# Gathering edge tiles in groups of eight halves, with the membership products between two row products

**Trace summary.** How to read it: one execution, slowest core, us unless ns; L and a number is a source line. 1 busy time by engine, 2 the same in 40 slices (tenths; PEclk the granted TensorE clock), 3 DMA queues, 4 the chain that set the end, 5 groups by cost and what they waited for, 6 DMA issues and landing times. The chain is left out here.

```text
span 3129.0 us, 46533 instructions
## 1 busy us (share of the span) xinstructions
PE 2379.4 (76%) x10229; PEld 1620.9 (52%) x10230; DVE 1761.2 (56%) x6232; ACT 1228.7 (39%) x3908; POOL 1126.8 (36%) x1101
## 2 busy tenths in 40 slices
PE   0115888882888878888788887800699999999998
PEld 0113444441666555656565565600476767776775
DVE  7775444443788888888888876830122222222222
ACT  6001223230666666666666663200233333333332
POOL 0000000003777777777777770047111111111111
PEclk9999999895788899898988987955799999999999
DMA  3000111116434443434434455748112221212221
GB/s 148 0 0 18 61 62 63 63 61 207 105 106 105 105 105 105 106 104 106 106 105 105 106 95 118 231 155 272 45 30 32 30 32 30 32 30 32 31 32 25
DMA packets 156692, 258.73 MB, mean 83 GB/s; under 512 B 28097, under 2 KB 109122, under 8 KB 155766
## 3 DMA queue, kind: packets, MB, share of 16 engines
q0 software_dynamic: 62592, 143.11, 20.2%
q1 hardware_dynamic: 93942, 113.93, 11.8%
HBM read 183.18 MB, written 73.75 MB: 82 GB/s over the span
## 5 line engine op out<-in xcount | busy, mean ns | idle before, releaser
L745 POOL DMA_INDIRECT arena<-table,arena x880 | 862.9, 981 | 1015.4 <-DVE arena L826 747.7
L772 PE MATMUL psum<-arena 128*128 128x257 f32 x1760 | 642.7, 471 | 186.0 <-DVE arena L867 162.4
L772 PEld LDWEIGHTS psum<-arena 128*128 128x128 f32 x1760 | 319.5, 218 | 418.5 <-issue 303.8
L1262 PE MATMUL psum<-arena 128*128 x1696 | 534.8, 458 | 1.3 <-ACT arena L1337 0.7
L867 DVE SCALAR_TENSOR_TENSOR arena<-arena,psum 128x257 f32 x880 | 423.2, 481 | 105.1 <-issue 73.7
L1364 DVE TENSOR_TENSOR arena<-psum,arena 128x341 f32<-128x341 f32 x212 | 109.0, 514 | 640.9 <-ACT arena L1319 454.0
L1395 POOL DMA_INDIRECT out<-arena x106 | 164.8, 1554 | 755.7 <-ACT arena L1345 748.0
L1262 PEld LDWEIGHTS psum<-arena 128*128 128x128 f32 x1696 | 306.0, 190 | 162.6 <-issue 38.5
L795 ACT ACTIVATE arena<-arena 128x128 f32<-128x128 bf16 x880 | 281.0, 390 | 226.6 <-DVE arena L881 226.1
L1295 PE MATMUL psum<-arena 128*128 x1272 | 312.8, 388 | 1.1 <-ACT arena L1327 1.1
L808 ACT ACTIVATE arena<-arena 128x128 f32<-128x128 bf16 x880 | 281.1, 390 | 7.1
(11 more groups left out here) (316 smaller groups left out, 3148.0 us busy)
## 6 DMA issues: line engine op xcount, KB each, us to landing
arena<-table,arena POOLq DMA_INDIRECT x880, 2.8
expert_in<-arena SPq DMA_DIRECT2D x1, 13674.0 KB
arena<-expert_in SPq DMA_DIRECT2D x106, 129.0 KB, 2.1
mix_inputs<-arena SPq DMA_DIRECT2D x100, 128.0 KB, 2.0
arena<-mix_inputs SPq DMA_DIRECT2D x50, 256.0 KB, 3.0
arena<-xn SPq DMA_DIRECT2D x98, 128.0 KB, 3.3
arena<-in_w SPq DMA_DIRECT2D x6, 1364.0 KB, 15.4
out<-arena SPq DMA_DIRECT2D x51, 128.0 KB, 2.3
```

The costliest lines, as they stand in the source:

```text
L745: pool.indirect_dma_start(rows_in[j][:, q * TW:(q + 1) * TW], None, table_d[:, :], bass.IndirectOffsetOnAxis(ap=col_all[:, t:t + 1], axis=0))\
L772: mm(psum[4 + q][:, 0:C + 1], weight[b][:, q * P:(q + 1) * P], rows_in[g][:, q * TW:q * TW + C + 1], start=True, stop=True).then_inc(S("pr ...
L1262: last = mm(psum[1 + 2 * h + m][:, 0:FH], xst[b][:, c * P:(c + 1) * P], w13_sb[:, bass.ds(e * (4 * F) + (c * 2 * F + m * F + h * FH), FH)] ...
```

**Starting point.**

| what | value |
|---|---|
| time, median of 3 runs | 3126.45 us (3125.88 to 3127.02) |
| the profiled execution's own time | 3131.26 us |
| its span, first to last instruction | 3129.0 us |
| mean granted TensorE clock, share of full speed | 0.897 |
| busy share: TensorE products / VectorE / ScalarE / GpSimd | 76% / 56% / 39% / 36% |
| busy in the stretch 1400 to 1600 us: TensorE / VectorE / ScalarE / GpSimd | 165.57 / 171.06 / 132.26 / 151.74 us of 200 |
| first gather issued | 751.30 us |
| last product of the stage added by VectorE | 1918.95 us |

**Task.**

```python
def _L0_gnn_ref(features, indices, W_layer, b_layer, w_a1, b_a1, w_a2, b_a2):
    h = features @ W_layer.T + b_layer
    a1 = (h @ w_a1.T + b_a1)[:, 0]
    a2 = (h @ w_a2.T + b_a2)[:, 0]
    row, col = indices[0], indices[1]
    v = jax.nn.leaky_relu(a1[row] + a2[col], negative_slope=0.01)
    m = jax.ops.segment_max(v, row, num_segments=n)
    ev = jnp.exp(v - m[row])
    s = jax.ops.segment_sum(ev, row, num_segments=n)
    return jax.ops.segment_sum((ev / s[row])[:, None] * h[col], row, num_segments=n)
...
xn = _layernorm(x)
x = x + _L0_gnn_ref(xn, stack([src, dst]), ...) + _L0_mix_ref(xn)   # linear attention
x = x + _L0_ffn_ref(_layernorm(x), ...)                             # 8 experts, top 2
```

**Modification.** Groups have eight tiles in two halves of four (`G, H = 8, 4`), and there are 110 of them. The gathered rows live in a ring of ten halves. Small VectorE and ScalarE operations run once per eight tiles. The loop has fewer turns in flight: TensorE's order in a turn is transposes of half 0, row products of half 0 of the group before, transposes of half 1, membership products of all eight tiles, row products of half 1 of the group before. The levels are kept in one long table, so two copies per group go away, and `alpha` is found by a Relu and an Exp on ScalarE. The first columns of two buckets are packed into one integer, so VectorE loads four registers per eight tiles and splits them. The clearing of `acc` moves from ahead of the loop into its first turn.

The diff, cut to its core:

```diff
 GT = 880
-G = 4
+G, H = 8, 4
 NG = GT // G
-RING = 8
+RING = 10
...
+            for u in range(2 * NG):
+                j = u % RING
+                if u >= RING:
+                    pool.wait_ge(S("product_done"), (u - RING + 1) * H)
+                for q in range(H):
+                    t = u * H + q
+                    pool.indirect_dma_start(rows_in[j][:, q * TW:(q + 1) * TW], None, table_d[:, :],
+                                            bass.IndirectOffsetOnAxis(ap=col_all[:, t:t + 1], axis=0))\
+                        .then_inc(S(f"rows_in{j}"), 16)
...
+            def turn(g, h):
+                if g >= 1:
+                    pe.wait_ge(S("member_ready"), 2 * (g - 1) + h + 1)
+                    pe.wait_ge(S("max_done"), 2 * (g - 1) + h + 1)
+                for q in range(H):
+                    pe.wait_ge(S("masked_ready"), g * G + h * H + q + 1)
+                    last = nc.tensor.transpose(psum[h][:, q * P:(q + 1) * P], masked[h][:, q * P:(q + 1) * P], ident[:, :])
+                last.then_inc(S("masked_turned"), 1)
+            def product(g, h):
+                for q in range(H):
+                    t = g * G + h * H + q
+                    pe.wait_ge(S("weight_ready"), t + 1)
+                    if t >= H:
+                        pe.wait_ge(S("acc_done"), t - H + 1)
+                    mm(psum[4 + q][:, 0:C + 1], weight[h][:, q * P:(q + 1) * P],
+                       rows_in[(2 * g + h) % RING][:, q * TW:q * TW + C + 1], start=True, stop=True)\
+                        .then_inc(S("product_done"), 1)
+            def levels(g):
+                pe.wait_ge(S("shift_ready"), g + 1)
+                if g >= 2:
+                    pe.wait_ge(S("z_ready"), g - 1)
+                for q in range(G):
+                    t = g * G + q
+                    if q % H == 0:
+                        pe.wait_ge(S("member_ready"), 2 * g + q // H + 1)
+                    last = mm(psum[2 + g % 2][:, 2 * q:2 * q + 2], member[q // H][:, q % H * P:(q % H + 1) * P],
+                              level[:, t:t + GT + 2:GT + 1], start=True, stop=True)
+                last.then_inc(S("edge_done"), 1)
+            for i in range(NG + 1):
+                if i < NG:
+                    turn(i, 0)
+                if i >= 1:
+                    product(i - 1, 0)
+                if i < NG:
+                    turn(i, 1)
+                if i < NG:
+                    levels(i)
+                if i >= 1:
+                    product(i - 1, 1)
 
...
+            def fade(g):
+                act.wait_ge(S("rise_ready"), g + 1)
+                if g >= 1:
+                    act.wait_ge(S("alpha_ready"), g)
+                a(rel[:, :], rise[:, :], ACT.Relu).then_inc(S("rel_ready"), 1)
+                act.wait_ge(S("rel_ready"), g + 1)
+                if g >= 3:
+                    act.wait_ge(S("acc_done"), (g - 2) * G)
+                a(alpha[g % 3][:, :], rel[:, :], ACT.Exp, scale=-1.0).then_inc(S("alpha_ready"), 1)
+            for i in range(NG + 1):
+                if i < NG:
+                    mask(i, 0)
+                if i >= 1:
+                    weigh(i - 1, 0)
+                if i < NG:
+                    mask(i, 1)
+                if i >= 1:
+                    weigh(i - 1, 1)
+                if i < NG:
+                    members(i, 0)
+                    members(i, 1)
+                    fade(i)
...
+            def running(g):
+                dve.wait_ge(S("max_done"), 2 * g + 2)
+                if g >= 1:
+                    dve.wait_ge(S("lin_steps"), g)
+                v.tensor_tensor_scan(nb_c[g % 2][:, 1:G + 1], same[:, g * G:(g + 1) * G], tile_max[:, :], nb_c[1 - g % 2][:, G:G + 1],
+                                     ALU.mult, ALU.max).then_inc(S("nb_steps"), 1)
+            def lines(g):
+                dve.wait_ge(S("nb_steps"), g + 1)
+                if g >= 1:
+                    dve.wait_ge(S("shift_ready"), g)
+                v.scalar_tensor_tensor(lin[:, :], nb_c[g % 2][:, 1:G + 1], shift[:, :], a1t[:, g * G:(g + 1) * G],
+                                       ALU.subtract, ALU.add).then_inc(S("lin_steps"), 1)
+            def tops(g):
+                dve.wait_ge(S("lin_steps"), g + 1)
+                v.scalar_tensor_tensor(m_all[:, 1 + g * G:1 + (g + 1) * G], lin[:, :], SLOPE, lin[:, :], ALU.mult, ALU.max)\
+                    .then_inc(S("shift_ready"), 1)
+            def rises(g):
+                dve.wait_ge(S("shift_ready"), g + 1)
+                if g >= 1:
+                    dve.wait_ge(S("rel_ready"), g)
+                v.tensor_tensor(rise[:, :], m_all[:, 1 + g * G:1 + (g + 1) * G], m_all[:, g * G:(g + 1) * G], ALU.subtract)\
+                    .then_inc(S("rise_ready"), 1)
+            pick(0)
+            for i in range(NG + 2):
+                if i < NG:
+                    offsets(i)
+                if 1 <= i <= NG:
+                    scores(i - 1)
+                if i >= 2:
+                    add(i - 2, 4)
+                if 1 <= i <= NG:
+                    slopes(i - 1)
+                if i >= 2:
+                    add(i - 2, 5)
+                if 1 <= i <= NG:
+                    exponents(i - 1)
+                if i >= 2:
+                    add(i - 2, 6)
+                    add(i - 2, 7)
+                if i + 1 < NG:
+                    pick(i + 1)
+                if i == 0:
+                    v.memset(acc[:, :], 0.0).then_inc(S("acc_cleared"), 1)
+                if 1 <= i <= NG:
+                    fetch(i - 1)
+                if i < NG:
+                    heights(i, 0)
+                if i == 1:
+                    dve.wait_ge(S("acc_cleared"), 1)
+                if 1 <= i <= NG:
+                    add(i - 1, 0)
+                if i < NG:
+                    heights(i, 1)
+                if 1 <= i <= NG:
+                    add(i - 1, 1)
+                if i < NG:
+                    running(i)
+                if 1 <= i <= NG:
+                    add(i - 1, 2)
+                if i < NG:
+                    lines(i)
+                if 1 <= i <= NG:
+                    add(i - 1, 3)
+                if i < NG:
+                    tops(i)
+                    rises(i)
 
```

More of the change, by code:

```diff
@@ L221, in build @@
         a1t_at = at[4]
-        a1t, same = take(4, GT), take(4, GT)
-        bt_i = take(4, GT, I32)
-        tile_f, tile_i = same, bt_i
+        level = take(4, 2 * GT + 1)
+        a1t, m_all = level[:, 0:GT], level[:, GT:2 * GT + 1]
+        same = take(4, GT)
+        bt_i = take(4, GT // 2, I32)
+        tile_f, tile_i = same, level[:, GT:2 * GT].bitcast(I32)
+        bt_f = take(2, GT, I32, parts=1)
         restart(2)
@@ L227, in build @@
         col_all = take(2, GT, I32)
-        lane_all = take(2, GT, I32)
+        rows = take(2, RING * H * TW)
+        rows_in = [rows[:, j * H * TW:(j + 1) * H * TW] for j in range(RING)]
         lane_row = take(2, GT // 2, BF16)
         iota_b = take(2, P // 2, BF16)
-        at[5], ends[5] = R3 + (NE - LATE) * 4 * F, R4
[L233 to L246, removed]
+        nb_c = [take(2, G + 1) for _ in range(2)]
+        a2s = [take(2, G) for _ in range(2)]
+        tile_max, lin, rise = take(2, G), take(2, G), take(2, G)
+        score, leaky, zarg = take(2, G), take(2, G), take(2, G)
+        rel = take(2, G)
+        wexp = [take(2, G) for _ in range(2)]
+        alpha = [take(2, G) for _ in range(3)]
+        at[5], ends[5] = R3 + (NE - LATE) * 4 * F, R4
+        hot = [take(5, G * P // 2, BF16) for _ in range(3)]
+        masked = [take(5, H * P) for _ in range(2)]
+        member = [take(5, H * P) for _ in range(2)]
+        weight = [take(5, H * P) for _ in range(2)]
+        lane_all = masked[0][:, 0:GT // 2].bitcast(I32), masked[1][:, 0:GT // 2].bitcast(I32)
         at[4] = a1t_at
@@ L676, in tables_tensor @@
             mm = nc.tensor.matmul
-            H = GT // 2
+            HW = GT // 2
             pe.wait_ge(S("kw_ready"), 1)
@@ L686, in tables_tensor @@
             for h in range(2):
-                mm(psum[1 + h][:, 0:H], ones[0:NT, :], prod[0:NT, h * H:(h + 1) * H], start=True, stop=True)
-                mm(psum[3 + h][:, 0:H], a1_rows[0:NT, :], ohb[0:NT, h * H:(h + 1) * H], start=True, stop=True)
-                mm(psum[5 + h][0:1, 0:H], bweight[0:NT, :], ohb[0:NT, h * H:(h + 1) * H], start=True, stop=True)
+                mm(psum[1 + h][:, 0:HW], ones[0:NT, :], prod[0:NT, h * HW:(h + 1) * HW], start=True, stop=True)
+                mm(psum[3 + h][:, 0:HW], a1_rows[0:NT, :], ohb[0:NT, h * HW:(h + 1) * HW], start=True, stop=True)
+                mm(psum[5 + h][0:1, 0:HW], bweight[0:NT, :], ohb[0:NT, h * HW:(h + 1) * HW], start=True, stop=True)
             mm(psum[0][:, 0:1], ones[0:1, :], small[0:1, 2:3], start=True, stop=True).then_inc(S("tables_done"), 1)
@@ L716, in tables_vector @@
             for h in range(2):
[L717 to L729, removed]
```

(135 more changed lines are left out.)

96 lines of the change are left out of this document (2 added, 94 removed).

**Predicted.** GpSimd's gathers bound before; now TensorE's work plus idling, 8.5 + 2.7 = 11.2 us per group, would. Over 110 groups +121 us, clock +30, clearing +10.8, landings and drain -20: about +140, so 3265 us, range 3215 to 3360.

**After the run.** New time over old: 1.0405, so slower.

The changed kernel, whose groups are eight tiles in two halves, takes 3254.16 us (median of 8 runs, 3251.58 to 3257.7) against 3126.85 us beside it: a ratio of 1.0405, 95% interval 1.0393 to 1.0416. It is 127 us slower.

What follows compares the result with a forecast made beforehand.

Steps and rivals of the forecast that it cites:

- that stand: TensorE idling ahead of the membership products while VectorE reduces, scans and forms the levels: estimated 2.7 us per eight tiles.
- TensorE's work per eight tiles is 8.5 us: Gather stage, unchanged TensorE work: row products 5.4 us, eight transposes 1.2, membership records 1.9, together 8.5 us.
- Moments of the halved clock: perhaps 30 us: Gather stage: moments of halved TensorE clock, hidden under GpSimd until now, count in full, perhaps 30 us.
- The clearing, 10.8 us, delays a chain that bounds: Start of the gather stage: clearing `acc`, 10.8 us, now delays the first turn of a chain that bounds.
- Slow landings and drain give back 20 us: End of the gather stage: slow landings vanish behind the backlog and the drain is shorter, saving some 20 us.
- The way to the other side: Gather stage: VectorE's fewer small operations close the hole to 1.5 us, GpSimd bounds, about 3120 us; faster had chance 0.08.

**Why the prediction was right, and where its sum was not.**

The forecast was 3265 us, in a range of 3215 to 3360; 3254.16 us were measured. Direction, place and the waiting engine were right: GpSimd set the pace before, at about 10.1 us for eight tiles, and the change put the membership products right behind the transposes of the same group, so that TensorE stands in its queue while VectorE reduces, scans and forms the levels. The forecast put that stand at 2.7 us; the trace shows 2.74 us in most turns, 317.5 us in all. That the sum came so near was partly luck: two of its terms were wrong in opposite ways, as the steps below show.

The main cause of the 127 us is that stand, together with the lower TensorE clock that it brings: a turn of eight tiles takes 11.49 us instead of 10.15, and the granted clock in the stage is 0.80 where it was 0.87 to 0.93. Two runs show both halves. With three adds moved out of VectorE's way from the last maxima to the levels, and TensorE's order left alone, the stand fell to 1.51 us (194.0 us in all), the clock stayed at 0.80 to 0.83, and the ratio went from 1.0405 to 1.0109. With the stand left in place and nearly filled by useless products, the clock rose (0.865 to 0.914 over the span) and the ratio fell to 1.0139. The two gains, 73% and 66% of the loss, come to more than the whole: it takes the long stand and the low clock together to lift the turn over GpSimd's pace, and when either is taken away GpSimd bounds again, or nearly so.

Step by step:

- "TensorE's work per eight tiles is 8.5 us." Mis-sized. It took 1.35 us for four records of the row products from a stretch in which pairs of them waited for an add to free their PSUM bank. Without that wait eight records take 1.95 us, not 2.70, and where the wait for the levels was filled with useless products, a turn at full clock with that wait in it took 10.14 us (60 of 100 turns there took 10.13 to 10.50). The forecast said 11.2.
- "Moments of the halved clock: perhaps 30 us." Mis-sized the other way. From a turn of 10.14 us to the mean of 11.49 us are 1.35 us, by which the lower clock would cost some 150 us over 110 turns (an estimate from these two numbers). The two errors cancel: 11.2 us and 30 us over 110 turns is a turn of 11.47 us, and 11.49 was measured. What failed is the notion that the stand on its own lifts the turn over GpSimd's pace; at full clock it would have come out at about that pace.
- "The clearing, 10.8 us, delays a chain that bounds." The delay is there: the first maxima come at 775.25 us, 11.4 us behind the transposes that they need, once the clearing is done. But it did not add to the time of before, as the first gather took 1.23 us instead of 14.66 and the first membership products came 2.1 us sooner all the same. The forecast missed that half. Why the first gather was so long before was not tried.
- "Slow landings and drain give back 20 us." They gave about 21: from the first membership products to the end of the last add, 109 turns of 10.15 us leave 33.6 of 1140.0 us before, and the 109 turns of the kernel after, 1252.0 us, leave 12.6 of 1264.6 us.
- The way to the other side, the stand closed to 1.5 us and GpSimd as the bound at 3120 us, is what the three moved adds made: a stand of 1.51 us, GpSimd idle as little as before in its gathers (267.8 us in sum against 267.7), 3160.41 us. The 40 us between came from gathers that had grown to 1026 ns in the mean; with the one-hot rows built in two halves as well they took 971 ns, and the kernel 3115.27 us, a ratio of 0.9976 to the kernel before. So groups of eight as such cost nothing.

The place of the membership products is not the whole story: moved behind the row products of half 1 and nothing else changed, the kernel took 3270.89 us, because those row products wait for the same three adds, and because the next row products, with the membership products now just ahead of them, wait 1.81 us a turn for weights that are formed from the levels. With the adds ahead of the maxima as well it took 3174.33 us; the 1.81 us stayed.

What stays open is the time of a whole kernel with the stand at an untouched full clock; the run with the filled stand still has turns at half clock (0.85 to 0.95 by stretches).

**What to carry to other kernels.**

When an engine that works in order is given a product right behind what that product depends on, find the whole chain of the other engine in between, small adds and all, and take from it what need not be there. A wait on TensorE is priced with the clock that follows it, not by its length alone: compare the shortest and the longest time of the same instruction in the trace. And take the duration of a matmul from rows in which it waits for nothing; a row paced by freed banks hides how much room there is.

**What the runs showed of the hardware.**

A partly filled wait did nothing for the clock and a nearly filled one did much: with 1.40 us idle in most turns the granted clock was 0.80, as with 2.74 us; with 0.5 to 0.75 us idle in most turns it was 0.85 to 0.95. A stand of 1.51 to 1.76 us without filling left it at 0.80 to 0.83.

A gather that starts while VectorE builds one-hot rows, an operation with both inputs in SBUF, is held until that ends. The timeline of the kernel with the three adds behind the levels, and then of the one with half builds as well:

```profile
1404.97 1.22 DVE L881 TENSOR_TENSOR arena<-arena 128x1024 bf16<-128x1024 bf16 x1
...
1405.50 1.52 POOL L748 DMA_INDIRECT arena<-table,arena  x1 [0.30 <-issue]
```

```profile
1406.48 0.68 DVE L882 TENSOR_TENSOR arena<-arena 128x512 bf16<-128x512 bf16 x1
...
1406.96 1.03 POOL L748 DMA_INDIRECT arena<-table,arena  x1 [0.30 <-issue]
```

The gathers end at 1407.02 and 1407.99 us, both 0.83 us after the build (1406.19 and 1407.16 us), where an undisturbed gather takes 0.95 us. In the first of the two kernels 106 of the 880 gathers start during such a build, and the median of them ends 0.83 us after it. The clearing of `acc`, 10.81 us of writing alone, held none of the gathers beside it in the kernel after. The Trainium skill, "SBUF — State Buffer", section "Who interferes with whom", states that a VectorE instruction with two SBUF inputs contends with a GpSimd instruction that reads SBUF and that one with at most one input, outside its two-port modes, does not; these rows agree. One row stands aside: in the kernel before, the gather that began 2.35 us ahead of the clearing took 14.66 us and ended 1.50 us behind it (765.96 and 764.46 us). No run shows what held it.
